# A graph layer and a mixture of experts on one core: unread products between the aggregation and the gate, and the first experts' weights read in place

## The chip, the cores and the metric

The kernel runs on one core of one Trainium2 chip. The metric is the device time of one execution in microseconds (us), lower is better. A core has TensorE (PE, matrix products; PEld is its weight loads), VectorE (DVE), ScalarE (ACT), GpSimd (POOL) and SyncE (SP, which here issues transfers), each with an instruction queue of its own. They wait for one another by semaphores alone. The kernel is written out by hand in this way: every wait (`wait_ge`) and every increment (`then_inc`) stands in the code, and each engine does its instructions in the order in which they are written.

## The reference

```python
x = x + gnn(layernorm(x), src, dst, W1, b1, W2, b2)      # x: 6250 x 256, 200000 edges
#   agg = segment_sum(x[edge_col], edge_row); h = agg + x; out = (h @ W1 + b1) @ W2 + b2
x = x + ffn(layernorm(x), gate_w, gate_b, w1, b1, w2, b2, gamma, beta)
#   gate_logits = x @ gate_w + gate_b                     # 16 experts
#   topk_vals, topk_idx = top_k(gate_logits, 2); topk_w = softmax(topk_vals)
#   h = relu(x @ w1[e] + b1[e]); expert_out = h @ w2[e] + b2[e]    # 256 -> 512 -> 256
#   y = x + sum(topk_w * selected expert_out); return layernorm(y) * gamma + beta
```

## The kernel before

The 6250 nodes are 49 tiles of 128 rows (NT). The program is a sequence of stages.

The first sorts the edges on VectorE while TensorE computes the node features times W1 @ W2, the second aggregates them: for each tile, TensorE builds adjacency blocks from one-hot matrices (L1259) and multiplies them with the features (L1269), and VectorE adds the sums to x (L751, L753, semaphore s_x1). The one-hots are comparisons on VectorE (L739); POOL adds each node's own row (L370 to L377).

**The gate stage** follows. VectorE finishes the moments of all rows, ScalarE normalises tile after tile (L1126, s_yn). TensorE turns each tile with two fp32 transposes (`gate_T`, L1299), VectorE copies the result out of PSUM (L795, s_ynE), and three tiles later TensorE multiplies it with the gate's weights (`gate`, L1306: fp32, 16 columns; it shows as four instructions a tile). Five PSUM banks are used in turn; bank 7 is not among them. When the last tile is normalised, POOL adds beta to all 49 tiles (L386), SyncE stores them as xb_d, and when the last logits are there (s_lg), VectorE picks the two best experts of each row, ranks the rows, and makes chunks of 128 rows that share an expert (L810 onwards; semaphore s_erow tells that each chunk's expert is known, s_token that its rows are). Then ScalarE and VectorE split the experts' weights, loaded by SyncE, into fp16 high and low halves that stay in SBUF as `wts` (ACT L1145, DVE L922; s_wlo).

**The experts' stage** has 113 chunks (NCH). A chunk j is gathered by POOL (L393), turned by TensorE (`chunk_T`, L1349), split into halves by VectorE (L936, L938, s_xl), multiplied with the up-weights (`up`, L1360, 24 products), passed through ScalarE's Relu with the bias b1s (L1155, and L1159 for its high half), split again by VectorE (L945), multiplied with the down-weights (`down`, L1372), scaled and given the bias wb2 by VectorE (`result`, L952, L955), and scattered to o_d by POOL (L406). TensorE's order is chunk_T(j + 2), up(j + 1), down(j). The expert of a chunk is a number on the chip. `down` addresses `wts` by a register. `up` reads one of four copies `ups` (UR = 4, in the space `keys`), which SyncE makes from `wts` by a transfer of 512 KB for every chunk (L533); with it go the transfers for b1s (L536, on the same semaphore) and wb2 (L539, 128 KB). The copy for chunk j waits until up(j - 4) is done.

**The last stage** takes groups of seven tiles (GR = 7, seven groups). For each, SyncE brings back the normalised rows and x (`reload`, 2 x 896 KB), POOL brings the experts' two results per row from o_d (L417, tables k = 0 and 1), VectorE mixes them in (L976 for k = 0, L980 for k = 1), and ScalarE and VectorE normalise; SyncE writes out (`put`). reload(0) is issued ahead of the experts' stage.

## Time and profile before

| what | value |
|---|---|
| median of 3 runs | 1555.71 us (1552.61 to 1556.92) |
| the profiled execution's own time | 1557.32 us |
| its span, first to last instruction | 1555.6 us |
| busy: PE, DVE, ACT, POOL | 1184.7, 1189.9, 994.8, 599.9 us |
| mean granted TensorE clock | 0.868 of 2.4 GHz |

Times in the rows below are microseconds from the start of the span of that one execution. "Busy" leaves out register and semaphore instructions and the issuing of transfers. A row of a timeline gives start, duration, engine, line and operation, and in square brackets how long the engine had been idle and what it waited for; matmuls overlap in the pipeline, so the distance between two starts says more than a duration. PEclk 1.00 is 2.4 GHz and 0.50 is 1.2 GHz.

### The profile page before, as it was taken

Reading aid. Unit: us, or ns where it says so; the run is one execution under the profiler, and the core shown is the slowest. Engines: PE = TensorE matmul, PEld = TensorE weight load, DVE = VectorE, ACT = ScalarE, POOL = GpSimd, SP = SyncE. Lnnn points to the kernel's source line nnn. Section 1 sums busy time; section 2 is a strip of 40 time slices with the busy share of each in tenths; the row PEclk is TensorE's granted clock in tenths of the full one; section 3 lists DMA queues with packets and bytes.
Section 4 is the critical chain, followed back from the end, with each engine's and each line's share of the span. In section 5 each row is a group of like instructions: output and inputs, shape, how many; then the busy total and the mean of one; then the engine's idle time right before and its main releaser. Section 6 shows DMA issues by size and latency. Waiting matters only on the chain.

```text
span 1555.6 us, 31637 instructions
## 1 busy us (share of the span) xinstructions
PE 1184.7 (76%) x9827; PEld 798.6 (51%) x9827; DVE 1189.9 (76%) x2024; ACT 994.8 (64%) x2086; POOL 599.9 (39%) x561
## 2 busy tenths in 40 slices
PE   3048309999999999999999997703099999999300
PEld 2035205555555555555555557703088888888200
DVE  7999978777777677777776654499778888888497
ACT  6637775666666666666666666007578888888375
POOL 2000009443344333444443201701057777777310
PEclk8569758999999999999999995557599999999755
DMA  8012351111111111011101101627899999999797
GB/s 238 0 34 82 96 167 57 42 32 38 40 41 41 41 40 36 23 41 40 41 28 41 32 0 35 211 93 236 295 308 320 324 323 322 320 323 323 240 357 257
DMA packets 144598, 216.17 MB, mean 139 GB/s; under 512 B 29876, under 2 KB 110283, under 8 KB 144404
## 3 DMA queue, kind: packets, MB, share of 16 engines
q1 hardware_dynamic: 127242, 168.11, 32.4%
q0 software_dynamic: 15936, 45.91, 9.4%
q10 hardware_dynamic: 1330, 1.05, 0.4%
q8 instruction: 44, 0.72, 0.2%
q14 instruction: 46, 0.38, 0.1%
HBM read 114.07 MB, written 41.46 MB: 100 GB/s over the span
## 4 chain that ended last, share of the span: by engine, by line
PE 70%; DVE 21%; DMA 5%; ACT 2%; issue 1%; SPq 1%; POOL 0%; ACTq 0%; DVEq 0%; POOLq 0%
PE ps L1269 35%; PE ps L1360 10%; PE ps L1372 9%; PE ps L1259 9%; DVE keys L663 4%; DVE keys L662 4%; PE ps L1306 2%; PE ps L1299 2%; PE ps L1349 2%; DVE stats L638 1%; DMA arena<-xb_d 1%; ACT arena L1145 1%; DVE arena L689 1%; DVE arena L976 1%; DVE arena L980 1%
## 5 line engine op out<-in xcount | busy, mean ns | idle before, releaser
L1269 PE MATMUL ps<-arena 128*128 128x512 f16 x2548 | 655.3, 380 | 0.0
L1100 ACT ACTIVATE arena<-ps 128x512 f16<-128x512 f32 x637 | 379.3, 596 | 235.2 <-PE ps L1259 232.3
L739 DVE TENSOR_TENSOR arena<-kp,arena 128x1664 f16<-128x1664 f16 x196 | 225.5, 1151 | 121.1 <-PE ps L1259 65.3
L1269 PEld LDWEIGHTS ps<-arena 128*128 128x128 f16 x2548 | 223.0, 98 | 151.7 <-issue 1.4
L1259 PEld LDWEIGHTS ps<-arena 128*128 128x128 f16 x2548 | 196.3, 98 | 146.4 <-DVE arena L739 4.1
L1259 PE MATMUL ps<-arena 128*128 128x128 f16 x2548 | 247.0, 220 | 3.8 <-DVE arena L739 3.8
L739 DVE TENSOR_TENSOR arena<-listed,arena 128x1664 f16<-128x1664 f16 x196 | 231.9, 1183 | 0.0
L1155 ACT ACTIVATE arena<-ps,b1s,back 128x128 f32<-128x128 f32 x452 | 180.3, 449 | 66.4 <-DVE arena L945 41.2
L393 POOL DMA_INDIRECT xr<-yn_d,token x113 | 130.5, 1155 | 142.1 <-DVE target L916 74.8
L1360 PE MATMUL ps<-arena,keys 128*128 128x128 f16 x2712 | 172.3, 221 | 9.3 <-DMA b1s<-arena 9.3
L1360 PEld LDWEIGHTS ps<-arena,keys 128*128 128x128 f16 x2712 | 162.5, 99 | 12.3 <-issue 9.7
L1372 PE MATMUL ps<-arena 128*128 x904 | 165.5, 326 | 0.3 <-DVE arena L945 0.2
L945 DVE TENSOR_TENSOR arena<-arena 128x256 f16<-128x256 f32 x226 | 95.0, 420 | 58.6 <-ACT arena L1159 56.0
L406 POOL DMA_INDIRECT o_d<-arena,target x113 | 111.9, 990 | 70.6 <-DVE arena L955 66.7
L365 POOL DMA_INDIRECT arena<-keys_d,idx x49 | 53.0, 1081 | 191.6 <-PE ps L1252 182.5
L370 POOL TENSOR_TENSOR small<-arena 128x256 f32<-128x256 f16 x49 | 55.4, 1130 | 151.5 <-DMA arena<-y_d 150.5
L1372 PEld LDWEIGHTS ps<-arena 128*128 128x128 f16 x904 | 83.6, 98 | 44.8 <-issue 1.1
L1159 ACT ACTIVATE arena<-arena 128x256 f16<-128x256 f32 x226 | 94.1, 416 | 7.2
L375 POOL TENSOR_SCALAR small<-small,scale 128x256 f32<-128x256 f32 x49 | 88.6, 1809 | 10.1 <-POOL small L372 10.1
L1024 ACT ACTIVATE arena<-arena,thr 104x1924 f16<-104x1924 int32 x49 | 92.3, 1888 | 0.0
L353 POOL DMA_DIRECT2D keys_d<-keys x1 | 0.7, 727 | 212.7 <-DVE bit L575 212.7
L751 DVE SCALAR_TENSOR_TENSOR arena<-ps,scale,arena 128x256 f32 (+1 forms) x49 | 23.7, 484 | 72.4 <-PE ps L1269 72.4
(263 smaller groups left out, 1588.1 us busy)
## 6 DMA issues: line engine op xcount, KB each, us to landing
keys<-arena SPq DMA_DIRECT2D x113, 512.0 KB
keys<-in_L_ffn_w_dram SPq DMA_DIRECT2D x44, 512.0 KB, 3.7
arena<-in_L_ffn_b_dram SPq DMA_DIRECT2D x113, 128.0 KB
arena<-y_d SPq DMA_DIRECT2D x101, 128.0 KB, 2.4
arena<-in_L_ffn_w_dram SPq DMA_DIRECT2D x16, 512.0 KB, 9.9
y_d<-arena SPq DMA_DIRECT2D x49, 128.0 KB, 1.8
yn_d<-arena SPq DMA_DIRECT2D x1, 6272.0 KB, 20.0
xb_d<-arena SPq DMA_DIRECT2D x1, 6272.0 KB, 19.9
```

The source lines that it names most:

```text
L393: nc.gpsimd.indirect_dma_start(out=xr[:, j % XR, :], out_offset=None, in_=yn_d, in_offset=bass.IndirectOffsetOnAxis(ap=token[:, j:j + 1], ...
L406: nc.gpsimd.indirect_dma_start(out=o_d, out_offset=bass.IndirectOffsetOnAxis(ap=target[:, j:j + 1], axis=0), in_=eo[:, j % LR, :], in_offs ...
L739: last = V.tensor_tensor(hot[:, part, :].rearrange("p g (v w) -> p g v w", w=4), values.rearrange("p (g v w) -> p g v w", g=1, w=4).to_bro ...
L945: V.tensor_tensor(hT[:, u, 1, part], hs[:, u, part], hT[:, u, 0, part], ALU.subtract).then_inc(s_hl, 1)
L1024: A.activation(junk[:, S % 2, :], srcs, ACT.Sign, bias=thr[0:R, S:S + 1], scale=2.0, accum_out=sums[:, S:S + 1]).then_inc(s_sign, 1)
L1100: A.activation(aT[:, g, :], ps[:, (u * NG + g) % 3, :], ACT.Copy).then_inc(s_at, 1)
L1155: A.activation(hs[:, j % 2, a * 128:(a + 1) * 128], ps[:, 2 + 4 * (j % 2) + m, (a % 2) * 128:(a % 2 + 1) * 128], ACT.Relu, bias=b1s[:, j % ...
L1159: A.activation(hT[:, j % 2, 0, part], hs[:, j % 2, part], ACT.Copy).then_inc(s_hh, 1)
L1259: last = T.matmul(ps[:, (u * NG + g) % 3, j * 128:(j + 1) * 128], ohk[:, g * 4 + j, :], ohs[:, g * 4 + j, :], start=True, stop=True)
L1269: last = T.matmul(ps[:, 3 + u, :], aT[:, g, j * 128:(j + 1) * 128], yk[:, g * 4 + j, :], start=g == j == 0, stop=g == NG - 1 and j == 3)
L1360: last = T.matmul(ps[:, 2 + 4 * u + m // 2, (m % 2) * 128:(m % 2 + 1) * 128], ups[j % UR][:, w * UPS + a * EH + m * 128:w * UPS + a * EH + ...
L1372: last = T.matmul(ps[:, 4 + u, F:2 * F] if h else ps[:, 4 + u, :], hT[:, u, h, m * 128:(m + 1) * 128], both[:, 0:F] if h else both, start= ...
```

## The change

In TensorE's program, 30 products whose result nobody reads (ones16 by 512 columns of `pat`, fp16, into PSUM bank 7) come behind the aggregation, and one more at the head of each of the 52 rounds of the gate stage. In the experts' stage the first four chunks read their up-weights from `wts` by a register, so the copies begin with chunk 4, and those of chunks 4 to 7 wait for nothing; reload(0) moves behind the copy for chunk 12; b1s and wb2 get semaphores of their own, s_bias, for which ScalarE waits ahead of its Relus, and TensorE no longer waits for b1s. In the last stage the two tables from o_d have a semaphore each: VectorE begins with the first when that alone is there, POOL issues group 1's loads only when group 0's first has landed, and SyncE's reload(2) waits for group 0's second. The two semaphores s_z and s_z16 become one, at the kernel's start.

```diff
@@ gpsimd
             for g in range(NT // GR):
+                if g == 1:
+                    pool.wait_ge(s_ob[0][0], 16)
                 if g >= 2:
...
                     pool.dma_start(ob[g % 2][k][:, 0:full, :], o_d[row:row + full * NP, :].rearrange("(t p) f -> p t f", p=NP)
-                                   ).then_inc(s_ob[g % 2], 16)
+                                   ).then_inc(s_ob[g % 2][k], 16)
@@ sync
-            reload(0)
             for j in range(NCH):
                 this = expert(words, j, nc.sync)
                 if j >= UR:
-                    sp.wait_ge(s_l1, 2 * HA + (j - UR + 1) * HA)
-                sp.dma_start(ups[j % UR], wts[:, DS(this, 1), 0:2 * UPS].rearrange("p e n -> p (e n)")).then_inc(s_ups[j % UR], 16)
+                    if j >= 2 * UR:
+                        sp.wait_ge(s_l1, 2 * HA + (j - UR + 1) * HA)
+                    sp.dma_start(ups[j % UR], wts[:, DS(this, 1), 0:2 * UPS].rearrange("p e n -> p (e n)")).then_inc(s_ups[j % UR], 16)
+                if j == 3 * UR:
+                    reload(0)
                 if j >= WB:
                     sp.wait_ge(s_hh, 2 * (j - WB + 1))
-                sp.dma_start(b1s[:, j % WB, :], b1T[:, DS(this * HA, HA)]).then_inc(s_ups[j % UR], 16)
+                sp.dma_start(b1s[:, j % WB, :], b1T[:, DS(this * HA, HA)]).then_inc(s_bias[j % WB], 16)
                 if j >= WB:
                     sp.wait_ge(s_eo, j - WB + 1 + LR)
-                sp.dma_start(wb2[j % WB], eb2[DS(this, 1), :].to_broadcast([128, F])).then_inc(s_wb[j % WB], 16)
+                sp.dma_start(wb2[j % WB], eb2[DS(this, 1), :].to_broadcast([128, F])).then_inc(s_bias[j % WB], 16)
...
-            sp.wait_ge(s_ob[0], 32)
+            sp.wait_ge(s_ob[0][1], 16)
             reload(2)
@@ vector, mix(g)
-                dve.wait_ge(s_ob[g % 2], g // 2 * 32 + 32 + (32 if g == NT // GR - 1 else 0))
+                landed = g // 2 * 16 + (32 if g == NT // GR - 1 else 16)
+                dve.wait_ge(s_ob[g % 2][0], landed)
...
+                dve.wait_ge(s_ob[g % 2][1], landed)
@@ scalar, hidden(j)
                 act.wait_ge(s_ffn, j + 1)
+                act.wait_ge(s_bias[j % WB], j // WB * 32 + 32)
@@ tensor
+            def keep_busy(n):
+                for _ in range(n):
+                    T.matmul(ps[:, 7, :], ones16[:, :], pat[:, 0:512], start=True, stop=True)
             pe.wait_ge(s_gw, 32)
+            pe.wait_ge(s_con2, 7)
+            keep_busy(30)
             for t in range(NT + 3):
+                keep_busy(1)
                 if t < NT:
                     gate_T(t, t % len(GB))
                 if t >= 3:
                     gate(t - 3, (t - 3) % len(GB))
...
-            def up(j, u):
+            def up(j, u, e):
                 pe.wait_ge(s_xl, j + 1)
-                pe.wait_ge(s_ups[j % UR], j // UR * 32 + 32)
+                if j >= UR:
+                    pe.wait_ge(s_ups[j % UR], j // UR * 16)
+                held_ = ups[j % UR] if j >= UR else wts[:, DS(e, 1), 0:2 * UPS].rearrange("p e n -> p (e n)")
```

TensorE's instructions at the start of the gate stage, before: the loop of the aggregation ends, and the first four tiles are turned (L1299), with the first logits (L1306) behind the fourth.

```order
L1294 ISA
L1299 MATMUL ps<-ident,arena 128x128 [waits s_yn,s_gw,s_x1]
L1299 MATMUL ps<-ident,arena 128x128
L1299 MATMUL ps<-ident,arena 128x128 [waits s_yn]
L1299 MATMUL ps<-ident,arena 128x128
L1299 MATMUL ps<-ident,arena 128x128 [waits s_yn]
L1299 MATMUL ps<-ident,arena 128x128
L1299 MATMUL ps<-ident,arena 128x128 [waits s_yn]
L1299 MATMUL ps<-ident,arena 128x128
L1306 MATMUL ps<-gw,hst 128x16 [waits s_ynE]
L1306 MATMUL ps<-gw,hst 128x16
```

After, at the same place; L1320 is an unread product, L1306 is now `gate_T`, and `gate` (L1313) follows behind the fourth tile as before.

```order
L1320 MATMUL ps<-listed,ones 128x512 [waits s_con2,s_gw,s_x1]
L1320 MATMUL ps<-listed,ones 128x512 x30
L1306 MATMUL ps<-ident,arena 128x128 [waits s_yn]
L1306 MATMUL ps<-ident,arena 128x128
L1320 MATMUL ps<-listed,ones 128x512
L1306 MATMUL ps<-ident,arena 128x128 [waits s_yn]
L1306 MATMUL ps<-ident,arena 128x128
L1320 MATMUL ps<-listed,ones 128x512
L1306 MATMUL ps<-ident,arena 128x128 [waits s_yn]
L1306 MATMUL ps<-ident,arena 128x128
L1320 MATMUL ps<-listed,ones 128x512
L1306 MATMUL ps<-ident,arena 128x128 [waits s_yn]
```

Thirty-one unread products stand together, the last of them the first round's own, and every further round has one in front of its transposes.

TensorE's instructions at the start of the experts' stage, before: L1349 is `chunk_T`, L1360 is `up` of chunks 0 and 1.

```order
L1349 MATMUL ps<-ident,xr 128x128 [waits s_token,s_wlo,s_xld0]
L1349 MATMUL ps<-ident,xr 128x128
L1349 MATMUL ps<-ident,xr 128x128 [waits s_xld1]
L1349 MATMUL ps<-ident,xr 128x128
L1360 MATMUL ps<-arena,keys 128x128 [waits s_ups0,s_xl]
L1360 MATMUL ps<-arena,keys 128x128 x23
L1349 MATMUL ps<-ident,xr 128x128 [waits s_xld2]
L1349 MATMUL ps<-ident,xr 128x128
```

After (L1364 is `chunk_T`, L1377 is `up`, an ISA row is a register instruction that makes an address):

```order
L1364 MATMUL ps<-ident,xr 128x128 [waits s_token,s_wlo,s_xld0]
L1364 MATMUL ps<-ident,xr 128x128
L1364 MATMUL ps<-ident,xr 128x128 [waits s_xld1]
L1364 MATMUL ps<-ident,xr 128x128
L303 REGISTER_ALU
L1377 ISA [waits s_xl]
L1377 MATMUL ps<-arena 128x128 x2
L1377 ISA
L1377 MATMUL ps<-arena 128x128
L1377 ISA
L1377 MATMUL ps<-arena 128x128 x2
```

The wait for s_ups has gone from the first `up`, and register instructions have come in among its products, 16 for each of the first four chunks.

SyncE's instructions at the same place, before: reload(0) (L519), the copy of up-weights (L533), b1s (L536) and wb2 (L539) of chunk 0.

```order
L298 TENSOR_LOAD small
L519 DMA listed<-yn_d 128x7x256 [waits s_parked,s_wlo]
L519 DMA listed<-xb_d 128x7x256
L303 REGISTER_ALU
L303 ISA
L533 DMA keys<-arena 128x2048
L536 ISA
L536 DMA b1s<-arena 128x4
L539 ISA
L539 DMA arena<-in_L_ffn_b_dram 128x256
```

After: b1s (L540) and wb2 (L543) of chunks 0 and 1 directly behind the wait for the weights.

```order
L298 TENSOR_LOAD small
L303 REGISTER_ALU [waits s_parked,s_wlo]
L303 ISA
L540 DMA b1s<-arena 128x4
L543 ISA
L543 DMA arena<-in_L_ffn_b_dram 128x256
L303 REGISTER_ALU x2
L303 ISA
L540 DMA b1s<-arena 128x4
L543 ISA
L543 DMA arena<-in_L_ffn_b_dram 128x256
```

Neither reload(0) nor a copy of up-weights stands ahead of the biases of chunks 0 to 3 any more; the first copy is issued behind them, and reload(0) behind the copy for chunk 12.

## Rows read from the trace of the kernel before

**Rows 1.** The page: TensorE's granted clock in 40 slices of 38.9 us, tenths of 2.4 GHz.

```profile
PEclk8569758999999999999999995557599999999755
```

**Rows 2.** Windows of the gate stage: us, busy of each engine, PEclk, DMA share, GB/s.

```profile
939.00:944.00 5.00, 0.00 (x0) 0.00 (x0) 3.71 (x15) 0.34 (x1) 0.82 (x1) 0.50 0.13 32
...
946.00:1000.00 54.00, 54.00 (x278) 53.85 (x276) 20.16 (x48) 23.49 (x47) 31.43 (x47) 0.50 0.36 120
```

**Rows 3.** Timeline of one tile of the gate stage: start us, us, engine, line, operation.

```profile
948.52 0.67 PE L1299 MATMUL ps<-ident,arena 128*128 128x128 f32 x2
...
948.98 0.87 PE L1306 MATMUL ps<-gw,arena 128*128 128x16 f32 x4
...
949.69 0.67 PE L1299 MATMUL ps<-ident,arena 128*128 128x128 f32 x2
```

**Rows 4.** Timeline, from the last aggregated tile to the gate stage's first transpose.

```profile
936.98 0.48 DVE L753 SCALAR_TENSOR_TENSOR arena<-ps,scale,arena 128x256 f32<-128x256 f32 x1
...
944.01 12.41 ACT L1126 ACTIVATE arena<-arena,shift,rstd  x25 [1.17 <-DVE shift L632]
...
944.75 2.09 PE L1299 MATMUL ps<-ident,arena 128*128 128x128 f32 x8 [8.42 <-ACT arena L1126]
```

**Rows 5.** Timeline of the experts' stage's start; SPq is SyncE issuing a transfer.

```profile
1117.30 0.37 SPq L519 DMA_DIRECT2D listed<-yn_d  x1
...
1118.68 0.42 DVE L938 SCALAR_TENSOR_TENSOR arena<-ps,arena 128x256 f16<-128x256 f32 x1
...
1127.89 2.72 PE L1360 MATMUL ps<-arena,keys 128*128 128x128 f16 x24 [9.28 <-DMA b1s<-arena]
...
1133.36 1.46 PE L1372 MATMUL ps<-arena 128*128 x8
```

**Rows 6.** Chain that ended last, in order of time: ahead of the experts' stage.

```profile
1073.45 14.65 ACT arena L1145 x14
...
1119.23 8.53 DMA b1s<-arena
```

**Rows 7.** Windows of the last stage, columns as in rows 2.

```profile
1468.00:1535.00 67.00, 0.00 (x0) 0.00 (x0) 56.69 (x154) 42.57 (x129) 10.36 (x12) 0.50 1.06 360
```

**Rows 8.** Timeline: TensorE at 2.4 GHz, in the aggregation and the experts' stage.

```profile
933.58 2.75 PE L1269 MATMUL ps<-arena 128*128 128x512 f16 x12
...
1134.65 0.38 PE L1349 MATMUL ps<-ident,xr 128*128 128x128 f32 x2
...
1134.87 1.50 PE L1360 MATMUL ps<-arena,keys 128*128 128x128 f16 x24
```

**Rows 9.** Timeline of the gate stage's end: POOL's additions and VectorE's first steps.

```profile
968.57 33.50 POOL L386 TENSOR_TENSOR arena<-arena 128x256 f32 x49 [28.75 <-ACT arena L1126]
...
1002.90 0.69 DVE L810 TENSOR_TENSOR arena<-ps,gb 128x512 f32<-128x512 f32 x1 [2.80 <-PE ps L1306]
...
1004.98 1.60 DVE L816 TENSOR_TENSOR keys<-arena,small 128x784 f32<-128x784 f32 x1
```

**Rows 10.** Windows of two other stretches with narrow or sparse products.

```profile
152.00:156.00 4.00, 3.12 (x15) 2.01 (x14) 4.00 (x9) 3.09 (x10) 0.00 (x0) 1.00 0.20 66
...
1060.00:1074.00 14.00, 8.16 (x133) 6.97 (x134) 13.56 (x27) 9.21 (x10) 0.00 (x0) 1.00 0.68 230
```

**Rows 11.** Groups of instructions between 905 and 1150 us: one-hot comparisons.

```profile
L739 DVE TENSOR_TENSOR arena<-kp,arena 128x1664 f16<-128x1664 f16 x5 | 5.1, 1024 | 4.8 <-PE ps L1259 3.8 <-ACT arena L1093 1.0
```

**Rows 12.** The page's groups, whole kernel: busy us, mean ns, idle before.

```profile
L739 DVE TENSOR_TENSOR arena<-kp,arena 128x1664 f16<-128x1664 f16 x196 | 225.5, 1151 | 121.1 <-PE ps L1259 65.3
...
L370 POOL TENSOR_TENSOR small<-arena 128x256 f32<-128x256 f16 x49 | 55.4, 1130 | 151.5 <-DMA arena<-y_d 150.5
```

**Rows 13.** Windows of the experts' stage.

```profile
1160.00:1440.00 280.00, 280.00 (x3329) 231.62 (x3328) 233.88 (x588) 227.96 (x587) 209.73 (x196) 1.00 0.94 322
```

**Rows 14.** Chain that ended last: the last stage's first load.

```profile
1463.54 7.42 DMA arena<-o_d
```

**Rows 15.** Waits in the last stage: us in total, times, longest.

```profile
DVE arena L976 <- DMA arena<-xb_d: 3.4, 2, 2.4
```

More of the change, by code:

```diff
@@ L248, in prog @@
         s_src, s_dst, s_pad, s_const, s_chain = (sem(n) for n in ("s_src", "s_dst", "s_pad", "s_const", "s_chain"))
-        s_z, s_z16, s_x, s_w = sem("s_z"), sem("s_z16"), sem("s_x"), sem("s_w")
+        s_z, s_x, s_w = sem("s_z"), sem("s_x"), sem("s_w")
         s_ends, s_endsT, s_first, s_firstT, s_firstE = (sem(n) for n in ("s_ends", "s_endsT", "s_first", "s_firstT", "s_firstE"))
@@ L278, in prog @@
         s_xld = [sem(f"s_xld{u}") for u in range(XR)]
-        s_wb = [sem(f"s_wb{u}") for u in range(WB)]
+        s_bias = [sem(f"s_bias{u}") for u in range(WB)]
         s_ct, s_xh, s_xl, s_l1, s_hs, s_hh, s_hl, s_ffn, s_eo = (
@@ L289, in prog @@
         s_ups = [sem(f"s_ups{u}") for u in range(UR)]
-        s_ob = [sem(f"s_ob{h}") for h in range(2)]
+        s_ob = [[sem(f"s_ob{h}{k}") for k in range(2)] for h in range(2)]
         s_sqr, s_y, s_v3, s_std3, s_sh3, s_norm, s_fin, s_xb = (
@@ L327, in _ @@
             P.memset(x_sb[:, NT - 1, :], 0.0).then_inc(s_z, 1)
-            P.memset(zeros, 0.0).then_inc(s_z16, 1)
+            P.memset(zeros, 0.0).then_inc(s_z, 1)
             pool.wait_ge(s_const, 6)
@@ L417, in _ @@
                     pool.dma_start(ob[g % 2][k][:, 0:full, :], o_d[row:row + full * NP, :].rearrange("(t p) f -> p t f", p=NP)
-                                   ).then_inc(s_ob[g % 2], 16)
+                                   ).then_inc(s_ob[g % 2][k], 16)
                     if full < GR:
-                        pool.dma_start(ob[g % 2][k][0:LAST, full, :], o_d[row + full * NP:row + full * NP + LAST, :]).then_inc(s_ob[g % 2], 16)
+                        pool.dma_start(ob[g % 2][k][0:LAST, full, :], o_d[row + full * NP:row + full * NP + LAST, :]).then_inc(s_ob[g % 2][k], 16)
         @block.sync
@@ L442, in _ @@
             sp.dma_start(eb1q[:, :], eb1.rearrange("e (c n) -> (e c) n", c=128 // X)).then_inc(s_eb1, 16)
-            sp.wait_ge(s_z16, 1)
+            sp.wait_ge(s_z, 2)
             sp.dma_start(y_d[NT * NP:, :], zeros.bitcast(fp16)).then_inc(s_ypad, 16)
@@ L948, in result @@
                 dve.wait_ge(s_ffn, j + 1 + 2)
-                dve.wait_ge(s_wb[j % WB], j // WB * 16 + 16)
+                dve.wait_ge(s_bias[j % WB], j // WB * 32 + 32)
                 if not (isinstance(turn, int) and turn == 0):
@@ L1360, in up @@
                         last = T.matmul(ps[:, 2 + 4 * u + m // 2, (m % 2) * 128:(m % 2 + 1) * 128],
-                                        ups[j % UR][:, w * UPS + a * EH + m * 128:w * UPS + a * EH + (m + 1) * 128],
+                                        held_[:, w * UPS + a * EH + m * 128:w * UPS + a * EH + (m + 1) * 128],
                                         xT[:, u, x, a, :], start=n == 0, stop=n == len(steps) - 1)
@@ L1381, in _ @@
                 if j + 1 < NCH:
-                    up(j + 1, (j + 1) % 2)
+                    up(j + 1, (j + 1) % 2, expert(words, j + 1, nc.tensor) if j + 1 < UR else None)
                 if j >= 0:
-                    this = expert(words, j, nc.tensor)
-                    down(j, j % 2, this)
+                    down(j, j % 2, expert(words, j, nc.tensor))
 _INS = ['x', 'src', 'dst', 'L0_gnn_W1', 'L0_gnn_b1', 'L0_gnn_W2', 'L0_gnn_b2', 'L0_ffn_gate_w', 'L0_ffn_gate_b',
```

## The prediction

> **What bounds the kernel now.** I read the granted clock over the slices first: TensorE stands at its lower level in several places, and one of them, slices 25 and 26, belongs to a stage in which TensorE is never idle [rows 1]. The stretches say it plainly: from 946 to 1000 us TensorE is busy all 54 us at a granted 0.50, which is 1.2 GHz, while VectorE works 20.2 us and ScalarE 23.5 [rows 2]. That is the gate stage, 49 tiles long. It follows 5 us in which TensorE did nothing. One tile takes 949.69 - 948.52 = 1.17 us: 0.46 for its two transposes and 0.71 for four narrow product instructions, each with its own fp32 weight load [rows 3]. The next limits are far below: ScalarE normalises 25 tiles in 12.41 us, 0.50 each [rows 4], and VectorE copies 48 tiles in 20.16 us, 0.42 each [rows 2]. So what this stage costs is TensorE's clock.
>
> Behind it comes a chain of VectorE, ScalarE and weight loads, which only shifts, and then the experts' stage. Its inputs are ready at 1118.68 + 0.42 = 1119.10, and TensorE begins at 1127.89 [rows 5]; the chain names the transfer of b1s, which landed 8.53 us after its issue [rows 6]. In front of it on SyncE's queue stand both halves of reload(0) and the first copy of up-weights. The tail is one of transfers: 1.06 busy share and 360 GB/s from 1468 to 1535 [rows 7].
>
> **The idle behind the aggregation.** The 30 products wait for the last s_x1, at 936.98 + 0.48 = 937.46; the first normalised tile is there at 944.01 + about 0.6 [rows 4]. A 128x512 f16 product at 2.4 GHz takes (2.75 - 0.38) / 11 = 0.215 us [rows 8], so 30 take 6.5 us and end at 943.9, with the first round's own product 944.1, inside the gap. They cost nothing. At 1.2 GHz they would take 12.9 us and hold up the first transpose by 5.7; but TensorE was at its full clock in the aggregation [rows 1] and waits only 937.46 - 936.33 = 1.1 us before they start, so I take 0.
>
> **The gate stage at 2.4 GHz.** Two transposes with their loads take 0.22 us there (1134.87 - 1134.65) [rows 8], against 0.46 [rows 3], so they halve. The four narrow products are not seen at 2.4 GHz; halved they are 0.36, left as they are 0.71. They are nearest to the transposes, which are also fp32 and also bring 128-column loads, so I take 0.36. With the new product a tile is 0.22 + 0.36 + 0.215 = 0.79 us; between 0.73, if the wide product hides a weight load, and 1.15, if the narrow ones do not halve. Three first tiles go at ScalarE's pace (1.5 us), 46 take 36.3, the last three rounds, without transposes, 1.7: 39.5 us. The stage now takes 1002.90 - 944.75 = 58.2 [rows 4, 9]. **Gain 18.6.**
>
> Does the clock stay up? Two stretches speak for it. From 152 to 156 us the same kind of transposes, between fp32 products of 256 columns, left it at 1.00 though TensorE idled 0.9 us of 4; from 1060 to 1074 it stood at 1.00 with TensorE busy only 8.2 of 14 us, on 128x116 f16 products [rows 10]. In the gate stage TensorE will not pause, and each tile brings 512 columns beside narrow work. Against it: the present stage, just as gapless, never rose [rows 2]. It started low, though; the new one starts high. A page speaks against the change: the Trainium skill, "TensorE: Matmul & The Clock Gate", Part 4, says that a transpose does not count as work that brings the full clock. No row here shows transposes alone. By that rule the wide product and the narrow ones must hold the clock by themselves; if they don't, it is the first rival.
>
> **Contention.** POOL adds beta to 49 tiles from 968.57 to 1002.07, and VectorE's chain now begins at 1002.90, just behind [rows 9]. Begun 18.6 us earlier it runs beside those adds. Seven of its instructions read two SBUF tensors of 784 columns, 1.6 us each [rows 9]. The onehot comparison, also with two SBUF inputs, averages 1.02 us where POOL is mostly idle and 1.15 over the kernel [rows 11, 12]: 13% and, since POOL is busy only part of that time, perhaps 20% under full overlap. 7 x 1.6 x 0.2 = 2.2; part of the chain stays clear; I take **+1.5**, between 0 and 5 (each of the seven waiting once for an add of 0.7). The Trainium skill, "SBUF — State Buffer" ("SBUF: two separate sides"), says of this port pair that it is an exclusive lock and that the loser blocks for a whole instruction. By it the loss would be the upper end, 7 x 0.7 = 4.9, and the total 3.4 us worse. POOL's own adds may double to the 1.13 us that its sum averages in the aggregation [rows 12], so the store of x_sb behind them starts some 10 us later than 1002. Its reader is ScalarE's weight conversion, at 1073.45 now and about 1056 then [rows 6]: cover enough. The weight loads wait on SyncE behind that store and for VectorE's expert words; they shift with the latter.
>
> **The start of the experts' stage.** Up-weights of chunks 0 to 3 are read in place, reload(0) goes behind chunk 12, and b1s no longer holds TensorE. It starts at s_xl, 1119.10, plus 0.15 for the wait: 1119.25 against 1127.89. **Gain 8.6.** ScalarE now waits for b1s and wb2 of the chunk; queued behind that wait are its Relus, and behind them VectorE's low halves and TensorE's down(0). The first two transfers are issued at about 1117.4 and 1118.3 with nothing ahead of them. TensorE does up(1) before down(0), which began 1133.36 - 1127.89 = 5.5 us after up(0) [rows 5]; a bias that lands by about 1122 costs nothing. Each of the four in-place chunks has 16 register instructions among its matmuls. What one costs isn't in a row: nothing, as for the four in every down, or one matmul slot, 1.50 / 24 = 0.063 us [rows 8], which makes 4.0 for all 64. Chunks 0 and 1 run at 1.2 GHz, where slots are twice as long and hide them; I take **+0.3**. The copies for chunks 4 to 7, 2 MB, are issued at once and needed from 5.5 + 3 x 2.86 = 14 us on.
>
> reload(0), 1.8 MB, meets a stage with a 0.94 busy share and 322 GB/s [rows 13]. At the 360 GB/s of the last stage [rows 7] it needs 5 us. A chunk is 34 matmuls and takes 280 x 34 / 3329 = 2.86 us, so the four slots give a copy about 8.6 us of lead. I take 0; without the lead it would cost up to 5.
>
> **The tail.** Group 0's first table is awaited alone, so VectorE may start earlier by half of the 7.42 us that both tables take now [rows 14]. But the queues are full up to 1535, and VectorE already waits 3.4 us for xb_d loads there [rows 7, 15]; starting early lengthens those waits. I take **-0.5**, between 0 and -3.7.
>
> **The sum.** -18.6 + 1.5 - 8.6 + 0.3 - 0.5 = -25.9. The profiled execution took 1557.3 us (its span 1555.6), 1.6 above the median of 1555.71. 1557.3 - 25.9 = 1531.4 in its own terms, 1529.8 for the median: **1530**.
>
> **The rivals.**
> - *The clock falls in the gate stage.* A tile then takes 1.17 + 0.43 = 1.60; the stage 3 x 0.89 + 46 x 1.60 + 3 x 1.14 = 80 us, 22 longer than now. With 8.8 from the other edits the time is 1569, or 1562 if the wide product hides a load of 0.15 a tile. A tile at 2.4 GHz gains 0.38 and one at 1.2 loses 0.43, so this is slower overall if the fall comes before about the 14th tile. For it: the page's rule, the present stage that never rose. Against: the two stretches of [rows 10].
> - *The start of the experts' stage gives nothing*, because ScalarE's bias wait, the register instructions or reload(0) in mid-stage take the 8.6 back: 1538.5. For it: 0.94 busy share. Against: slots four deep, nothing ahead of the first bias.
> - *The gate stage's gain is paid back downstream*: lock at its upper end and narrow products that do not halve. that is 3.4 and 0.36 x 49 = 17.6 more, 1551; half of it, 1540.
> - *The tail gains too*: 3.2 more, 1526.5. Against: VectorE's transfer waits.
>
> **How the numbers follow.** Forecast 0.69 (its own range 1524 to 1537: the sum with contention 0 to 5, tile 0.73 to 0.86, register cost 0 to 4.0); clock falls early 0.11; experts' start lost 0.08; paid back downstream 0.07; tail too 0.05. The clock's fall is left out, and the range takes in the rest: 1521 to 1546. 0.3% is 4.7 us, about what a measurement of this kernel can tell from no change. Faster 0.88, within it 0.02 (a late fall of the clock), slower 0.10.
>
> **What would show it.** Right: granted clock 1.00 from the aggregation through the gate stage; tile period 0.8; VectorE's first logits add near 984; up(0) within 0.3 us of s_xl and no stall after chunk 12; chunk period 2.86 as before; VectorE's waits on xb_d longer in the tail. Wrong: 0.50 anywhere in the gate stage, a period above 1.1, VectorE's 784-column steps above 2 us, ScalarE's first Relu later than 4 us after up(0), or TensorE waiting on s_ups behind reload(0).

## The result, and the profile after

The changed kernel takes 1545.12 us (median of 4 runs, 1544.44 to 1547.51) against 1555.38 (4 runs, 1552.61 to 1556.92): a ratio of 0.9947, 95% interval 0.9930 to 0.9963 (the quotient of the two medians is 0.9934). A second comparison on another chip gave 1545.34 against 1551.96, ratio 0.9952 (0.9935 to 0.9968). So it is about 0.5% faster, 7 to 10 us, where 26 were forecast. 1545 lies in the range; 1530 is 15 us short.

The page's row of the granted clock, which answers to [rows 1]: in the gate stage it shows full speed where it showed half.

```profile
PEclk9579759999999999999999999757599999999755
```

The gate stage in windows, with the columns of [rows 2], and one tile of it, as in [rows 3]: the clock is 1.00 throughout, and a tile takes 949.14 - 948.34 = 0.80 us.

```profile
938.00:980.00 42.00, 41.23 (x352) 36.00 (x349) 21.85 (x52) 25.51 (x50) 16.45 (x25) 1.00 0.41 137
980.00:1000.00 20.00, 0.00 (x0) 0.00 (x0) 19.90 (x5) 0.00 (x0) 17.02 (x26) 0.59 0.24 81
```

```profile
948.34 0.38 PE L1306 MATMUL ps<-ident,arena 128*128 128x128 f32 x2
948.56 0.52 PE L1313 MATMUL ps<-gw,arena 128*128 128x16 f32 x4
948.92 0.38 PE L1320 MATMUL ps<-listed,ones 128*128 128x512 f16 x1
949.14 0.38 PE L1306 MATMUL ps<-ident,arena 128*128 128x128 f32 x2
```

TensorE's and ScalarE's timeline ahead of it answers to [rows 4]: the products (31 with the first round's) run inside the gap, and TensorE still waits 0.28 us for the first normalised tile.

```profile
932.47 6.86 PE L1320 MATMUL ps<-listed,ones 128*128 128x512 f16 x31 [1.19 <-DVE arena L757]
939.62 0.44 PE L1306 MATMUL ps<-ident,arena 128*128 128x128 f32 x2 [0.28 <-ACT arena L1132]
```

```profile
938.97 2.58 ACT L1132 ACTIVATE arena<-arena,shift,rstd  x5 [1.16 <-DVE shift L636]
```

Now the stage's end, POOL's and then VectorE's timeline, which answer to [rows 9]. VectorE's first addition comes 23.4 us earlier than before (5.0 of them come from the stretch ahead of the gate stage, see the table below). Three operations on, the comparison of 784 columns (L820, L816 before) takes not 1.60 us but 16.86: it ends 1.46 us behind POOL's 49 additions, which run from 963.55 to 997.02.

```profile
963.55 33.47 POOL L386 TENSOR_TENSOR arena<-arena 128x256 f32 x49 [28.78 <-ACT arena L1132]
```

```profile
979.54 0.69 DVE L814 TENSOR_TENSOR arena<-ps,gb 128x512 f32<-128x512 f32 x1 [1.66 <-PE ps L1313]
980.15 0.43 DVE L815 TENSOR_TENSOR arena<-ps,gb 128x272 f32<-128x272 f32 x1
980.62 0.97 DVE L819 TENSOR_REDUCE small<-arena 128x49 f32<-128x784 f32 x1
981.62 16.86 DVE L820 TENSOR_TENSOR keys<-arena,small 128x784 f32<-128x784 f32 x1
998.52 1.63 DVE L821 SCALAR_TENSOR_TENSOR keys<-keys,eix 128x784 f32<-128x784 f32 x1
```

The experts' stage begins as forecast (TensorE's timeline, answering to [rows 5]): `up` follows VectorE's last half, which ends at 1110.88, by some 0.2 us.

```profile
1111.05 2.50 PE L1377 MATMUL ps<-arena 128*128 128x128 f16 x24 [0.65 <-DVE arena L942]
1113.62 2.10 PE L1377 MATMUL ps<-arena 128*128 128x128 f16 x24
1115.83 1.47 PE L1389 MATMUL ps<-arena 128*128 x8
```

But behind chunk 12 the stage stalls, which it did nowhere before. First SyncE's issues, then TensorE, then ScalarE:

```profile
1138.51 0.59 SPq L521 DMA_DIRECT2D listed<-yn_d  x1
1139.14 1.51 SPq L521 DMA_DIRECT2D listed<-xb_d  x1
```

```profile
1154.74 2.72 PE L1377 MATMUL ps<-arena,keys 128*128 128x128 f16 x24 [4.59 <-DMA keys<-arena]
1157.26 1.61 PE L1389 MATMUL ps<-arena 128*128 x8
```

```profile
1153.00 0.81 ACT L1162 ACTIVATE arena<-ps,b1s,back 128x128 f32<-128x128 f32 x2 [5.31 <-DMA arena<-in_L_ffn_b_dram]
```

The two halves of reload(0) took 9.7 and 13.4 us from issue to landing, and what was issued behind them came late. The stall brought a second cost: in it TensorE's granted clock fell to 0.50, from 1154.1 to 1157.5, and the `up` behind it ran at 1.2 GHz (a window with the columns of [rows 2]):

```profile
1154.20:1157.50 3.30, 2.75 (x25) 2.70 (x26) 2.43 (x6) 2.27 (x7) 0.45 (x1) 0.50 1.00 367
```

So of the 5.9 us that chunk 12 took beyond its 2.86, 4.6 are the wait, and some 1.2 are that clock: from `up` to `down` it is 1157.26 - 1154.74 = 2.52 us here and 1.34 at 2.4 GHz.

In the last stage (VectorE's timeline, the chain's first load as in [rows 14], and the waits, answering to [rows 15]) VectorE starts mixing earlier and then waits longer:

```profile
1458.68 2.86 DVE L981 SCALAR_TENSOR_TENSOR listed<-arena,small,listed 128x256 f32<-128x256 f32 x7 [12.80 <-DMA arena<-o_d]
```

```profile
1452.76 5.79 DMA arena<-o_d
```

```profile
DVE arena L981 <- DMA arena<-xb_d: 6.0, 2, 3.4
```

Laid side by side, the two profiled executions differ like this. A chunk is counted from the first product of its `down`.

| stretch | before | after | difference |
|---|---|---|---|
| start to first normalised tile (sort, aggregation) | 944.01 | 938.97 | -5.0 |
| to VectorE's first logits add | 58.9 | 40.6 | -18.3 |
| to the end of the 784-column comparison and the next start | 3.7 | 19.0 | +15.3 |
| to VectorE's last weight split | 110.7 | 110.5 | -0.1 |
| to the first down product | 16.1 | 6.8 | -9.3 |
| first to last chunk | 320.0 | 327.7 | +7.7 |
| to the end | 102.2 | 102.2 | 0.0 |

The first line is hardly an effect of the change: over the 18 profiles of this study's kernels, alike up to there but for before's, the gate stage's first eviction (VectorE's first copy out of PSUM) begins anywhere between 939.2 and 946.0 us, before's at 945.45 among them. So below I compare stretches that begin behind it, beside the medians. From the first eviction to the end, before took 610.1 us and after 605.6; a second profile of after took 601.5, since the stall was smaller in it.

### The profile page after: what moved, and what is told of

Read it like the earlier page. It is cut to its first block, busy times and chain, and to the rows that moved or that the text cites. A ratio compares the mean times of both kernels' runs of the same rounds, so it can differ in the third digit from the quotient of the medians.

```text
span 1545.8 us, 31973 instructions
## 1 busy us (share of the span) xinstructions
PE 1172.7 (76%) x9909; PEld 778.4 (50%) x9909; DVE 1204.4 (78%) x2024; ACT 995.4 (64%) x2086; POOL 600.4 (39%) x561
## 4 chain that ended last, share of the span: by engine, by line
PE 58%; DVE 23%; ACT 7%; DMA 6%; SPq 3%; issue 2%; POOL 0%; ACTq 0%; DVEq 0%; POOLq 0%
PE ps L1276 36%; PE ps L1266 9%; PE ps L1377 5%; PE ps L1389 5%; ACT arena L1162 4%; DVE keys L667 4%; DVE keys L666 4%; DMA arena<-xb_d 2%; ACT arena L1166 1%; DVE keys L820 1%; DVE arena L949 1%; PE ps L1313 1%; DVE arena L693 1%; DVE stats L642 1%; ACT arena L1151 1%
## 5 line engine op out<-in xcount | busy, mean ns | idle before, releaser
L1377 PE MATMUL ps<-arena,keys 128*128 128x128 f16 x2616 | 165.1, 220 | 4.7 <-DMA keys<-arena 4.6
L1377 PEld LDWEIGHTS ps<-arena,keys 128*128 128x128 f16 x2616 | 155.5, 98 | 5.9 <-issue 4.8
```

Source lines behind the costliest of these rows:

```text
L1377: last = T.matmul(ps[:, 2 + 4 * u + m // 2, (m % 2) * 128:(m % 2 + 1) * 128], held_[:, w * UPS + a * EH + m * 128:w * UPS + a * EH + (m + ...
```

## The experiments: VectorE beside POOL

Theory A: the comparison reads two tensors from SBUF and can't run while POOL's additions hold a port of SBUF; each addition takes it again before VectorE gets it. Rivals: the loss comes from the stores of yn_d and xb_d, or from the other edits, or is contention in proportion.

**Without the additions.** xb lacks beta, so the last stage's sums lack it.

```diff
-            with pool.Fori(0, NT) as t:
-                nc.gpsimd.tensor_tensor(x_sb[...t...], x_sb[...t...], bet[:, :], ALU.add).then_inc(s_xb, 1)
+            pool.sem_inc(s_xb, NT)
```

> The changed kernel without POOL's 49 additions of beta behind the gate stage (beta is left out of the result). In the changed kernel VectorE's first comparison of 784 columns with two SBUF inputs took 16.88 us instead of 1.60, and ended just as POOL's last addition did. Theory A (POOL's back-to-back additions hold the port that VectorE's second SBUF input needs): the comparison takes 1.6 us again, the chain behind it starts 15.3 us earlier, about 1530 us. Rival B (the stores of yn_d and xb_d slow VectorE's SBUF accesses): the stores now follow each other without a pause under that chain, the comparison still takes well over 5 us, and the time stays within 3 us of 1545.

**The additions early**, each behind its tile's normalisation.

```diff
-            pool.wait_ge(s_yn, NT)
-            with pool.Fori(0, NT) as t:
+            for t in range(NT):
+                pool.wait_ge(s_yn, t + 1)
                 (the addition of tile t)
```

> The changed kernel; POOL adds beta to tile t as soon as ScalarE has normalised tile t, and not after all 49. The additions start some 25 us earlier and end near 974, before VectorE's comparisons begin. Theory A: comparison 1.6 us, copies out of PSUM still 0.42 us since they read one tensor from PSUM, 1530 us. Rival C (what VectorE loses is given by the sum of POOL's work near it, wherever it stands): VectorE's 49 copies or TensorE's tile period of 0.80 us grow, and less than half of the 15 us comes back, 1538 or more.

Measured: 1530.70 us without (ratio to before 0.9860, 0.9844 to 0.9877), 1533.54 early (0.9883, 0.9857 to 0.9910). First VectorE's timeline without the additions and the window of that comparison, then POOL's and VectorE's timelines with them early:

```profile
982.05 1.61 DVE L817 TENSOR_TENSOR keys<-arena,small 128x784 f32<-128x784 f32 x1
```

```profile
982.00:983.60 1.60, 0.00 (x0) 0.00 (x0) 1.56 (x2) 0.00 (x0) 0.00 (x0) 0.50 1.04 346
```

```profile
941.67 33.60 POOL L386 TENSOR_TENSOR arena<-arena 128x256 f32<-128x256 f32 x49 [5.88 <-ACT arena L1130]
```

```profile
982.65 1.60 DVE L818 TENSOR_TENSOR keys<-arena,small 128x784 f32<-128x784 f32 x1
```

The additions take the same 33.6 us, and end at 975.3, before the comparison begins. By the medians 12 to 14 us come back by moving work that is itself off the path. The traces say it more closely: from VectorE's first addition to its last weight split it is 129.5 us in the changed kernel and 114.8 in both of these (114.4 before), so 14.7 of the table's 15.3. It is not the stores: without the additions they fill the queues beside the comparison, at a DMA share of 1.04, and it takes its 1.61 us; in the changed kernel the share was 0.07 during the 16.86.

**A gap between the additions**, at their old place:

```diff
+                if t:
+                    pool.wait_ge(s_xb, t)          # the addition before has ended
```

> POOL's additions written so that each waits for the signal of the one before, which leaves a short gap between them, at the same place as in the changed kernel. Theory A (VectorE is kept out because POOL's next addition always holds the port again before VectorE gets it, so a gap lets it in): the 784-column operation takes 2 to 3 us. Theory B (VectorE gets in only when POOL has nothing more to do): 15 to 17 us, longer if the additions themselves take longer.

One run: 1535.22 us. VectorE's timeline, and two rows of POOL's, all its additions and the one that begins beside the comparison:

```profile
982.75 1.60 DVE L820 TENSOR_TENSOR keys<-arena,small 128x784 f32<-128x784 f32 x1
984.39 1.92 DVE L821 SCALAR_TENSOR_TENSOR keys<-keys,eix 128x784 f32<-128x784 f32 x1
```

```profile
964.47 52.26 POOL L388 TENSOR_TENSOR arena<-arena 128x256 f32<-128x256 f32 x49 [28.57 <-ACT arena L1132]
...
982.93 1.87 POOL L388 TENSOR_TENSOR arena<-arena 128x256 f32<-128x256 f32 x1
```

With the gap VectorE gets in every time, at 1.6 to 1.9 us, and now POOL pays, off the path: the 49 additions take 52.3 us from first to last instead of 33.5. Ahead of VectorE's comparison each shows as 0.72 us; the one that begins behind the comparison's start shows as 1.87, and is over 0.4 us after the comparison. (The additions also stand unrolled here, but so they do in the early kernel, which took the same 33.6 us.) So it is starvation: what decided 15 us is that back-to-back additions left no opening.

**Which operations are kept out**: three more ahead of the comparison.

```diff
+ V.tensor_scalar(masked, values, 1.0, None, ALU.mult)                    # one SBUF input, 784 columns
+ V.tensor_tensor(masked[:, 0:32], ps[... bank 2], values[:, 0:32], ALU.add)  # PSUM and SBUF, 512 columns
+ V.tensor_tensor(which[:, 0], best[:, 0], best[:, 0], ALU.add)           # two SBUF inputs, 49 columns
```

> Three operations more on VectorE, written into a tile that is overwritten later, ahead of the one that took 16.9 us in the changed kernel and while POOL's additions run: one with one SBUF input of 784 columns, one with a PSUM and an SBUF input of 512 columns, one with two SBUF inputs of only 49 columns. Theory A (only an operation that reads two inputs from SBUF is kept out, whatever its size, until POOL is through): the first two take under 1.7 us, the 49-column one about 13 us, and the 784-column one then its plain 1.6 us. Theory B (size matters, or every operation is slowed by its share): the 49-column one takes under 0.5 us and the 784-column one 13 to 15 us, or the first two are slowed as well.

One run: 1549.24 us. VectorE's timeline:

```profile
983.74 0.97 DVE L819 TENSOR_REDUCE small<-arena 128x49 f32<-128x784 f32 x1
984.74 15.81 DVE L821 TENSOR_SCALAR arena<-arena 128x784 f32<-128x784 f32 x1
1000.59 0.69 DVE L822 TENSOR_TENSOR arena<-ps,arena 128x512 f32<-128x512 f32 x1
1001.32 0.21 DVE L823 TENSOR_TENSOR small<-small 128x49 f32<-128x49 f32 x1
1001.56 1.60 DVE L824 TENSOR_TENSOR keys<-arena,small 128x784 f32<-128x784 f32 x1
```

Both theories missed here: the operation with a single SBUF input was kept out already, so the two behind it met an idle POOL and tell nothing. What stands: an fp32 SBUF-to-SBUF operation with one input and a scalar is kept out as well (it ended 0.42 us behind the last addition, at 1000.13); the reduction ahead of it (0.97 us), the additions from PSUM (0.69, 0.43) and the copies from PSUM (0.42) are not. Whether size matters stays open. The Trainium skill, "SBUF — State Buffer" ("SBUF: two separate sides"), names two kinds of VectorE operation that compete with POOL for a pair of ports: one with two SBUF inputs, and one in a mode that uses both ports. The rows agree on the first. For the second they fit: the one-input operation did 784 columns in some 0.4 us once POOL was through, where the reduction took 0.97, but no row names its mode.

## The experiments: the unread products

> Neither the 30 products nor the one per tile; the other edits stay. If the products are worth what the two traces say (18.3 us at the end of the gate stage, of which 15.3 are lost again to POOL's additions, so 3 net), the tile period goes back to 1.17 us, VectorE's 784-column operation back to about 1.6 to 2.5 us, and the kernel takes 1547 to 1549 us. If the 15.3 us were a loss that came from another edit and not from the earlier end of the gate stage, the operation stays at 16.9 us and the kernel takes about 1563 us.

> The 30 products ahead of the gate stage, none in its tiles. If the clock stays at its upper level because PE is kept at work before and in the stage, it may start at the upper level and then fall: the tile period then goes from about 0.75 us to the 1.17 us of before within some tiles, and the stage takes between 41 and 59 us. If the 30 products alone hold it, all tiles take under 0.80 us.

> One product per tile and none ahead of the stage. If the per-tile product is enough to raise the clock: some first tiles at 1.2 us or more, then 0.80 us, the stage 43 to 50 us. If it takes the 30 to raise it: all tiles at 1.17 us or longer (the product added at the lower clock), the stage 59 to 75 us.

The edits are the removal of both, of `keep_busy(1)`, or of `keep_busy(30)`; the last two were run once each, at 1548.34 and 1544.07 us. From the first eviction to the first logits add: 39.5 us with both, 57.5 with neither, 56.7 with the 30 alone, 40.9 with the one per tile alone. Windows of the kernel with the 30 alone, then with the one per tile alone:

```profile
930.00:941.00 11.00, 9.13 (x46) 4.26 (x45) 7.49 (x27) 3.27 (x7) 2.19 (x1) 1.00 0.19 28
942.00:996.00 54.00, 53.84 (x275) 53.73 (x274) 18.82 (x45) 21.55 (x43) 33.37 (x49) 0.50 0.36 120
```

```profile
937.40:944.20 6.80, 3.86 (x16) 3.07 (x17) 3.02 (x9) 4.85 (x11) 0.00 (x0) 0.50 0.22 46
944.20:982.00 37.80, 37.68 (x331) 34.07 (x329) 19.21 (x46) 20.98 (x42) 17.74 (x26) 1.00 0.47 158
```

With the 30 alone the stage starts at 2.4 GHz and is at 1.2 GHz from 942 on, though TensorE is then busy for 53.84 of 54 us: its transposes and 16-column products did not hold the clock. With the product per tile alone it starts low and is at 2.4 GHz from 944.2. So the one per tile does the work, and the 30 beside it are worth 1.4 us. The Trainium skill, "TensorE: Matmul & The Clock Gate", Part 4 ("PE-mode transpose"), says that a transpose doesn't count as busy for the clock. The rows agree as far as they go: here the wide product had to hold the clock, and did, but they do not tell the transposes' part from that of the narrow products.

Without any, VectorE's comparison takes 1.61 us again, and the kernel 1549.03 us (ratio 0.9973, 0.9962 to 0.9984): 18 us at the gate stage are worth about 4 at the end, as long as POOL's additions stand where they are.

## The experiments: reload(0), the weights in place, the tail

**The reload elsewhere.** Behind the biases of chunk 3, in halves at chunks 12 and 36, or at the end of the stage:

```diff
-                if j == 3 * UR:
-                    reload(0)
+                if j == UR:                        # ahead of the first copy (reload early; with beta early: both)
+                    reload(0)
+                if j in (3 * UR, 9 * UR):          # or: two halves
+                    reload(0, (j // (9 * UR),))
+            reload(0)                              # or: behind the last chunk
             reload(1)
```

> The changed kernel with reload(0) issued behind the biases of chunks 0 to 3 and ahead of the first copy of up-weights, not behind the copy for chunk 12. In the changed kernel TensorE and ScalarE stood still for 5.9 us at chunks 12 and 13. Theory A (1.8 MB more than the queues can take beside a chunk's own traffic): the stall goes, DMA has room between 1112 and 1120 us, 1539 us. Rival (reading up-weights in place, or ScalarE's wait for two biases, makes the stall by itself at that place): a stall of about 5 us stays in the first 15 chunks, 1544 or more.

> Both edits of the two kernels before, early beta and early reload(0). If the two losses are separate, their gains add: 15.3 + 5.9 us from 1545.1, about 1524 us. If shorter VectorE work only makes another wait come last (the store of x_sb, the weight loads), the sum falls short by 4 us or more.

> The changed kernel with the reload of the first output group cut in two: its first tile (0.9 MB) is asked for at chunk 12, its second at chunk 36. Theory A (a backlog: 1.8 MB at once puts the queue about 10 us behind, more than the lead of the four up-weight slots, which is three chunks of 2.86 us; 0.9 MB puts it about 3 us behind, which the lead covers): the chunk intervals after 12 and 36 both stay at 2.86 to 3.2 us, the stage from first to last down product falls from 327.7 to 321 to 323 us, and the kernel takes 1539 to 1541 us. Theory B (the transfer costs its own time wherever it stands, as the transfers set the stage at a DMA share of 0.94): two stalls of about 2.5 to 3 us each, the stage stays at 326 to 328 us, and the kernel at 1544 to 1546 us.

> The changed kernel with the reload of the first output group moved out of the experts' stage, to just ahead of the reload of the second behind the last chunks. The stage from first to last down product falls from 327.7 to 321 to 322 us (no stall after chunk 12; what is left is the 1 us of the first chunks). If the transfer is hidden behind the stores and the first loads of the end, the end stays at 102 us and the kernel takes 1539 to 1541 us; if it delays the end's first tile by its own 1.8 MB at about 360 GB/s, 5 us, the kernel takes 1544 to 1546 us.

**Smaller pieces, with beta early**: four at chunks 12, 24, 36, 48, or one tile of 128 KB at every sixth chunk from 12.

> The two remedies together: POOL adds beta to each tile as soon as it is normalised, and the first group's reload goes in four pieces at chunks 12, 24, 36 and 48. With theory A of the reload: VectorE's 784-column operation takes 1.60 us, the experts' stage 321 to 322.5 us, the kernel 1526 to 1529 us. With theory B: 1531 to 1534 us, as with beta early alone (1533.5).

> POOL adds beta tile by tile behind the normalisation, and the first group's reload goes in 14 transfers of one tile (128 KB) at every sixth chunk from 12 on. If a small backlog is taken up by the lead of the slots: no chunk interval over 3.1 us from chunk 3 on, the stage 321 to 322 us, and the kernel 1526 to 1528 us, faster than with four pieces (323.0 us of stage). If each transfer costs its own time at the queue's rate whatever its size: the stage 323 to 326 us, the kernel 1529 to 1532 us.

| kernel | stage, us | longest stops beyond 2.86 us a chunk, from chunk 2 on | median, us |
|---|---|---|---|
| before | 320.0 | none | 1555.4, 1552.0 |
| after, two profiles | 327.7, 324.0 | 5.9; 2.6 | 1545.1, 1545.3 |
| reload early | 325.9 | 3.6, behind chunk 2 | 1544.4 |
| two halves | 323.4 | 0.5, 1.9 | 1545.2 |
| at the end | 321.0 | none; but 104.9 to the end | 1544.2 |
| beta early | 325.9 | 5.1 | 1533.5 |
| beta and reload early | 324.1 | 2.7 | 1529.5 |
| beta early, four pieces | 323.0 | 0.5, 0.4, 1.2 | 1529.6 |
| beta early, 14 pieces | 320.8 | none | 1531.0 |

The medians come from several chips and move by 2 us and more with the stretch ahead of the gate stage; the stage's length is what tells these kernels apart, and it moves too: over the 11 profiles with the whole reload(0) at chunk 12 it is some 324 to 328 us, and in the six with the longest stalls the clock fell there. So halves (323.4) and four pieces (323.0), one profile each, are hardly outside it; at the end (321.0) and 14 pieces (320.8) are. Putting the reload earlier only moved the stall, to the chunks whose copies then stood behind it; the 1539 us expected of it did not come, nor the 1524 of both edits or the 1539 to 1541 of the halves. Halves left 2.4 us, the 14 pieces nothing that shows, for the same bytes. So, as far as one profile of each can tell, the price was that of the backlog which the bytes make when they come at once. At the end of the stage the transfer cost 2.7 us of its own there.

From the first eviction to the end, the kernel with beta early and 14 pieces takes 583.8 us, 26.3 less than before, and its window of chunks shows the queue without a stall:

```profile
1127.00:1407.00 280.00, 279.94 (x3331) 232.88 (x3329) 234.11 (x588) 228.48 (x589) 212.10 (x196) 1.00 0.95 327
```

It is the best of these by that stretch; by the medians (ratio 0.9856, 0.9831 to 0.9881) it can't be told from the four pieces (0.9834, 0.9814 to 0.9855), and both beat the changed kernel by about 15 us.

**Copies back** for chunks 0 to 3, so that those for chunks 4 to 7 wait for `up` again; all else as changed:

```diff
-                held_ = ups[j % UR] if j >= UR else wts[:, DS(e, 1), 0:2 * UPS]...
+                held_ = ups[j % UR]                # with its transfer and its wait
```

> The changed kernel with the up weights of chunks 0 to 3 copied to the slots again before PE reads them, the reload still at chunk 12. If reading in place is what brought the start forward: the first down product comes 4 to 9 us later against VectorE's last weight split (6.76 us in the changed kernel), the first two chunk intervals go back from 3.6 and 3.1 us to 2.86 us, and the kernel takes 1548 to 1552 us. If moving the reload out of the way was enough, as the copies then land at once: 2 to 4 us later, and the kernel 1546 to 1548 us.

Measured: 1550.12 us (median of 10 runs, 1546.46 to 1554.10; ratio 0.9981, 0.9965 to 0.9996), against 1545.34 for the changed kernel on the same chip. TensorE's timeline, of the fastest of the ten:

```profile
1111.55 2.72 PE L1376 MATMUL ps<-arena,keys 128*128 128x128 f16 x24 [2.03 <-DMA keys<-arena]
1115.51 2.72 PE L1376 MATMUL ps<-arena,keys 128*128 128x128 f16 x24 [0.82 <-DMA keys<-arena]
```

From VectorE's last split to the first down product: 16.1 us before, 9.8 with copies, 6.8 in place. So 6.3 of the 9.3 came without reading in place, from taking reload(0) out of the way and from no longer waiting for b1s, which were not tried apart, and 3.0 from reading in place (with copies TensorE also came to 2.4 GHz later, at 1119.8 against 1113.2). The medians differ by 4.8 us; where the rest arises, the one profile does not show. Reading in place has a price too. `up` of chunks 2 and 3, TensorE's timeline of the changed kernel, and then of the one with copies:

```profile
1117.35 1.95 PE L1377 MATMUL ps<-arena 128*128 128x128 f16 x24
1119.41 1.47 PE L1389 MATMUL ps<-arena 128*128 x8
...
1120.94 1.50 PE L1377 MATMUL ps<-arena 128*128 128x128 f16 x24
1122.53 1.47 PE L1389 MATMUL ps<-arena 128*128 x8
```

```profile
1120.42 1.50 PE L1376 MATMUL ps<-arena,keys 128*128 128x128 f16 x24
1121.76 1.46 PE L1388 MATMUL ps<-arena 128*128 x8
```

From `up` to `down` it is 2.06 and 1.59 us in place and 1.34 from a copy, all at 2.4 GHz: 0.7 and 0.25 us more (0.9 and 0.25 in the second profile of the changed kernel). Each has the same 16 register instructions; that they are the cause is likely, but nothing was run that tells them from the change of place, and the two chunks differ.

**The old tail**, with beta early: one semaphore for both tables of a group, and no wait between the groups.

> POOL adds beta tile by tile, and the tail is put back to one semaphore for both loads of a group. The forecast gave the tail's edit 0.5 us: then the end, from the last down product, takes 102.7 us against 102.1 us with beta early alone. By the profile of the changed kernel it is worth nothing: 102.0 to 102.4 us, and the kernel within 1 us of beta early alone (1533.5).

Measured: 1531.19 us (ratio 0.9855, 0.9825 to 0.9884), no slower than beta early with the new tail (1533.54); from the last chunk to the end the two profiles agree within 0.2 us. Waits of VectorE in the last stage, with the old tail and then the new one:

```profile
DVE listed L976 <- DMA arena<-o_d: 15.6, 1, 15.6
DVE arena L976 <- DMA arena<-xb_d: 3.2, 2, 1.9
```

```profile
DVE listed L979 <- DMA arena<-o_d: 12.9, 1, 12.9
DVE arena L979 <- DMA arena<-xb_d: 5.6, 2, 3.1
```

2.7 us are won on the first table and 2.4 lost again on xb_d.

**The changed kernel once more:**

> The changed kernel once more, as it is, on the chip of the runs beside it. From the first eviction of the gate stage to the last instruction it took 605.6 us in its first profile; here 603 to 606 us, with the same 16.9 us of the 784-column operation and a stall of 2 to 6 us at chunks 12 and 13; 1544 to 1546 us.

1545.34 us; the comparison 16.88 us, the stall 2.6 us, 601.5 us from the first eviction to the end, slightly under what was expected.

## Why the prediction was wrong

- **The 30 products at 0**: right. They end before the first transpose can begin, 0.28 us later.
- **Gate stage, 18.6**: right, 18.3. The narrow products did halve, and the clock stayed up. With the 30 alone the clock did fall, and the stage gained 0.8 us.
- **Contention, +1.5 (0 to 5)**: this is the step that failed. It measured 15.3. I sized it from the one-hot comparisons of the aggregation, which lose some 13% beside a POOL whose operations have pauses [rows 11, 12], and at most one addition's length for each of seven operations. POOL's 49 additions have no pauses [rows 9], and the first VectorE operation that needs the port waited for the end of all that were left, (997.02 - 981.62) / 0.683 = some 22 of them. The upper end should have been their end less VectorE's new start at the comparison, by the rows of before 1002.07 - (1004.98 - 18.6) = 15.7 us [rows 9]. The Trainium skill, "SBUF — State Buffer" ("SBUF: two separate sides"), told the direction (an exclusive lock, the other side blocks); that this means one wait of one addition's length was my reading, and it gave 4.9. POOL's additions, which I thought might double, kept their 33.5 us.
- **Start of the experts' stage, -8.6**: right; 8.6 at `up` and 9.3 at the first down product.
- **Register instructions, +0.3**: 1.0 for reading in place, all of it seen in chunks 2 and 3; I had bounded the term by 4.0 for all four.
- **reload(0) in mid-stage at 0, "without the lead up to 5"**: wrong; 5.9 us in one profile (1.2 of them the fallen clock, which I had not thought of there), 2.6 in the other. 5 us of transfer at 360 GB/s was reckoned against 8.6 us of lead, as if the queue were idle; at a busy share of 0.94 [rows 13] little is left to work off a backlog, and the halves landed after 9.7 and 13.4 us.
- **The tail, -0.5**: 0. The mechanism forecast, an earlier start and longer waits for xb_d, was there, and cancelled.

Put together, -25.9 + 0.3 (gate stage) + 13.8 (contention) + 2.6 to 5.9 (reload) + 0.7 (registers) + 0.5 (tail) - 0.7 (start) gives -8.7 to -5.4, against -4.5 and -8.6 from the first eviction on in the two profiles. With the two causes taken away the same stretch is 26.3 us shorter than before; the forecast's sum without its contention term is 27.4. That the measured 1545 still fell inside the stated range, within 1 us of its upper end, says little for the argument: contention alone went 10 us beyond its own bounds. The rival "paid back downstream" had the right place and too small a price.

## What to carry to other kernels

When a change brings an engine's chain forward, list what runs at the new time on the engines with which it shares a port: here the cost was not a share of the overlap but the whole rest of a run of gapless instructions. Then move that run, if it is off the path, or put gaps in it. A big transfer in a stage whose queues are nearly full can cost more than its buffers' lead covers; in small pieces it fitted in.

## What the runs showed of the hardware that I had not expected

- One VectorE instruction of 1.60 us took 16.9 us beside gapless POOL additions of 0.68 us each; with each addition made to wait for the last, the same kind took 1.6 to 1.9 us, and the 49 additions 52.3 us instead of 33.5.
- An fp32 VectorE operation with a single SBUF input and SBUF output was kept out likewise (15.8 us), a reduction of the same 784 columns not (0.97 us).
- With 30 wide products ahead and none within, TensorE fell from 2.4 to 1.2 GHz at the gate stage's start (1.00 up to 941, 0.50 from 942 on) on transposes and 16-column products, and stayed there though busy 53.84 of 54 us; with one 512-column product for each tile it came from 0.50 to 1.00 there, and stayed.
- An `up` with 16 register instructions among its products, read in place, took 0.7 us longer at 2.4 GHz in one chunk and 0.25 in the next.
- A wait of 4.6 us on transfers in the experts' stage was followed by 3.4 us at a granted 0.50, 1.2 us more; in a run whose stop was 2.6 us the clock stayed at 1.00.
